# Half squares and reciprocal norms as 128x8 tiles turned by TensorE and spread by DMA within SBUF

**Trace summary.** One profiled execution on the slowest core, in us unless ns is written; L12 is line 12 of the kernel. 1 busy time (PEld: TensorE's weight loads), 2 busy tenths in 40 slices (PEclk: granted clock), 3 DMA queues, 4 the chain that ended last, 5 costly groups with the idle time before them and its releaser, 6 DMA issues.

```text
span 186.7 us, 2806 instructions; the slowest of 8 cores (183.5 to 186.7 us)
## 1 busy us (share of the span) xinstructions
PE 178.6 (96%) x1044; PEld 97.7 (52%) x1044; DVE 139.4 (75%) x259; ACT 71.9 (39%) x129; POOL 89.7 (48%) x109
## 2 busy tenths in 40 slices
PE   7699999999999999999999999999999999999980
PEld 3344444444444599645664554545564764444570
DVE  0377797997872139997998969889959999967132
ACT  0200964932922203023217135162425437565440
POOL 2000994724000000125498746458547987998621
PEclk9999999999999999999999999999999999999997
DMA  3994999970000000000000321205962202120221
GB/s 86 252 304 131 194 370 285 327 304 0 2 4 0 0 0 4 4 0 2 0 0 4 49 49 28 57 4 60 298 169 51 46 14 70 30 97 4 112 112 56
DMA packets 13468, 16.68 MB, mean 89 GB/s; under 512 B 8336, under 2 KB 8592, under 8 KB 13328
## 3 DMA queue, kind: packets, MB, share of 16 engines
q1 hardware_dynamic: 11552, 12.32, 23.0%
q10 hardware_dynamic: 1904, 4.19, 7.9%
HBM read 12.58 MB, written 2.10 MB: 79 GB/s over the span
## 4 chain that ended last, share of the span: by engine, by line
PE 65%; DVE 19%; DMA 9%; issue 3%; ACT 1%; POOLq 0%; DVEq 0%; POOL 0%; ACTq 0%
PE banks L418 24%; PE banks L456 16%; PE banks L525 10%; PE banks L549 9%; DMA wg<-k_row 6%; PE banks L573 6%; DMA xT<-xT 3%; DVE low_l L1085 2%; DVE k_row L1065 2%; DVE low_l L1077 2%; DVE sq L971 1%; DVE wvo L876 1%; DVE xs L1098 1%; DVE a_row L1055 1%; DVE total L1045 1%
## 5 line engine op out<-in xcount | busy, mean ns | idle before, releaser
L456 PE MATMUL banks<-zg 128*128 128x128 f16 (+3 forms) x216 | 25.0, 272 | 0.0
L456 PE MATMUL banks<-zl 128*128 128x128 f16 (+3 forms) x216 | 24.9, 272 | 0.0
L418 PE MATMUL banks<-wvo,xs 128*128 128x512 f16 x96 | 22.0, 379 | 0.1
L525 PE MATMUL banks<-vo,wl 128*128 128x512 f16 x96 | 21.7, 379 | 0.0
L525 PE MATMUL banks<-vo,wg 128*128 128x512 f16 (+1 forms) x120 | 21.6, 336 | 0.0
L418 PE MATMUL banks<-xs,wg 128*128 128x512 f16 x96 | 21.0, 379 | 0.0
L456 PEld LDWEIGHTS banks<-zl 128*128 128x128 f16 x216 | 16.3, 98 | 8.1
L456 PEld LDWEIGHTS banks<-zg 128*128 128x128 f16 x216 | 16.4, 100 | 7.2
L1275 POOL TENSOR_TENSOR norm<-sq,half 128x8 f32<-128x8 f32 x1 | 1.7, 1667 | 34.0 <-DVE sq L971 34.0
L549 PE MATMUL banks<-xT,low_l 128*128 128x512 f32 x32 | 16.1, 660 | 1.4 <-DMA xT<-xT 1.4
L525 PEld LDWEIGHTS banks<-vo,wg 128*128 128x128 f16 x120 | 11.7, 98 | 8.3 <-issue 0.2
(11 more groups left out here) (153 smaller groups left out, 318.8 us busy)
## 6 DMA issues: line engine op xcount, KB each, us to landing
mask<-adj SPq DMA_DIRECT2D x1, 4096.0 KB, 22.2
xs<-x ACTq DMA_DIRECT2D x1, 2048.0 KB, 11.7
y<-xs SPq DMA_DIRECT2D x7, 256.0 KB, 2.0
low_l<-WlT SPq DMA_DIRECT2D x4, 256.0 KB, 8.0
xT<-xT ACTq DMA_DIRECT2D x4, 256.0 KB, 9.0
xT<-xT ACTq DMA_DIRECT2D x2, 512.0 KB, 11.5
low_l<-Wg_blocks SPq DMA_DIRECT2D x2, 512.0 KB, 6.5
low_l<-Wv SPq DMA_DIRECT2D x2, 512.0 KB, 9.6
```

The source lines that it names most:

```text
L418: last = nc.tensor.matmul(out, left(a, c), right(b, c), start=(n == 0), stop=(n == len(passes) - 1))
L456: last = nc.tensor.matmul(gram[k][:, place], z[k][:, l, c, tokens], z[k][:, r, c, others], start=(c == 0 and n == 0), stop=(c == DC - 1 an ...
L525: last = nc.tensor.matmul(out, left[:, a, j, :], vo[:, b, j, cols], start=(n == 0), stop=(n == len(passes) - 1))
```

**Timings so far.**

| what | us |
|---|---|
| time of three runs | 187.77, 213.47, 214.11 |
| median | 213.47 |
| profiled execution, its own time | 188.39 |
| profiled execution, span of the slowest core | 186.7 (cores 183.5 to 186.7) |
| busy: PE / DVE / POOL / ACT | 178.6 / 139.4 / 89.7 / 71.9 |

**Computes.**

```python
z_l = h @ W_lang.T;  z_g = h @ W_grav.T;  v = h @ W_V.T            # h = x: 1024 x 512 a core
zn  = z_l / maximum(norm(z_l), EPS)
A_l = maximum(zn @ zn.T, 0) * not_eye
sq  = sum(z_g * z_g, axis=-1)
d2  = maximum(sq + sq.T - 2 * z_g @ z_g.T, 0)
A_g = exp(-d2 / (2 * sigma**2)) * not_eye
K   = w * rownorm(A_l * adj) + (1 - w) * rownorm(A_g * adj)         # adj 1024 x 1024; rownorm divides by the row's sum
y   = layernorm(x + (K @ v) @ W_O.T)
```

**Patch.** Each 128x8 column tile is turned by one TensorE transpose into an 8x128 tile in PSUM, ScalarE copies that into eight partitions of a spare part of a_row, and SyncE issues eight transfers, each of which reads one partition's 128 values 128 times and writes them to all partitions at their place in nsq_b or rn_b. The copies by VectorE are gone. The reciprocal norms are turned after the second V tile and no longer after the first Gram row, and VectorE computes them before v_lo(0) and the diagonal distances.

```diff
@@ -130,7 +130,7 @@
         banks = ctx.enter_context(nc.psum_tensor("banks", [P, BANKS, BANK], F32))
         gram = [banks[:, b:b + 2, :].rearrange("p b n -> p (b n)") for b in GRAM_BANKS]
         proj = [banks[:, 4, :], banks[:, 5, :]]
-        row_ps = [banks[:, 6, :], banks[:, 7, :]]
+        row_ps = [banks[0:NT, 6, n * P:(n + 1) * P] for n in range(2)]
         deg_ps = banks[:, 6, 0:2]
         dinv_ps = banks[:, 6, 2:4]
         spread_ps = banks[:, 7, 0:2 * P]
@@ -203,7 +203,7 @@
         proj_ready = signal("proj_ready")
         top_spread = signal("top_spread")
         gram_ready = [signal("gram_l_ready"), signal("gram_g_ready")]
-        spread_ready = signal("spread_ready")
+        column_turned = signal("column_turned")
         deg_ready = signal("deg_ready")
         coef_spread = signal("coef_spread")
         out_ready = signal("out_ready")
@@ -228,7 +228,8 @@
         w_lo = signal("w_lo")
         proj_drained = signal("proj_drained")
         gram_drained = [signal("gram_l_drained"), signal("gram_g_drained")]
-        spread_read = signal("spread_read")
+        column_copied = signal("column_copied")
+        column_spread = [signal("nsq_spread"), signal("rn_spread")]
         sq_ready = signal("sq_ready")
         nsq_ready = signal("nsq_ready")
         rn_ready = signal("rn_ready")
@@ -264,6 +265,8 @@
 
         uneven = a_row[:, 0, 0:P]
 
+        as_rows = [a_row[0:NT, 1, BANK + n * P:BANK + (n + 1) * P] for n in range(2)]
+
         def flat(t, axes):
             return t[:].rearrange(axes)
 
@@ -364,6 +367,16 @@
             sp.dma_start(lsig[:], log_sigma.broadcast_to([P, 1])).then_inc(scalars_loaded, DMA)
             sp.dma_start(mask[:], adj).then_inc(mask_loaded, DMA)
 
+            def spread(n, to):
+
+                sp.wait_ge(column_copied, n + 1)
+                for t in range(NT):
+                    sp.dma_start(to[:, t * P:(t + 1) * P],
+                                 as_rows[n][t:t + 1, :].unsqueeze(1).broadcast_to([1, P, P])).then_inc(column_spread[n], DMA)
+
+            spread(0, nsq_b)
+            spread(1, rn_b)
+
             def turn(i, part):
 
                 sp.wait_ge((k_hi_ready, k_lo_ready)[part], i + 1)
@@ -436,17 +449,13 @@
                              lambda a, d: wvo[:, a, d, :], proj_ready, right_part=pieces_of[WVO][0] if t == 0 else None,
                              between=between)
 
-            def spread(n, column, ready):
+            def turn_columns(n, column, ready):
 
                 pe.wait_ge(ready, 1)
                 if n > 0:
 
-                    pe.wait_ge(spread_read, HALVES * n)
-                for h in range(HALVES):
-                    for t in range(BANK // P):
-                        col = column[:, h * BANK // P + t:h * BANK // P + t + 1]
-                        last = nc.tensor.transpose(row_ps[h][:, t * P:(t + 1) * P], col.broadcast_to([P, P]), ident[:])
-                    last.then_inc(spread_ready, 1)
+                    pe.wait_ge(column_copied, n)
+                nc.tensor.transpose(row_ps[n], column[:], ident[:]).then_inc(column_turned, 1)
 
             def gram_passes(pieces, tokens, k):
 
@@ -483,7 +492,7 @@
 
                     pe.wait_ge(low_l_diag_ready, 1)
                     pe.wait_ge(low_g_ready, 1)
-                    pe.wait_ge(spread_read, 2 * HALVES)
+                    pe.wait_ge(column_copied, 2)
                 else:
 
                     for k in (L, G):
@@ -624,11 +633,12 @@
             pe.wait_ge(proj_drained, ZS)
             diagonal(G)
             diagonal(L)
-            spread(0, nsq, nsq_ready)
-            for t in range(V_FIRST):
-                v_job(t)
+            turn_columns(0, nsq, nsq_ready)
+            v_job(0)
+            v_job(1)
+            turn_columns(1, rn, rn_ready)
+            v_job(2)
             gram_row(0, G)
-            spread(1, rn, rn_ready)
             for i in range(NT):
                 def spreading(n, passes):
 
@@ -711,6 +721,10 @@
                 act.wait_ge(proj_ready, SETUP + t + 1)
                 nc.scalar.copy(vo[:, HI, t, :], proj[t % 2]).then_inc(proj_hi, 1)
 
+            def copy_columns(n):
+                act.wait_ge(column_turned, n + 1)
+                nc.scalar.copy(as_rows[n], row_ps[n]).then_inc(column_copied, 1)
+
             def diagonal_exponents():
 
                 act.wait_ge(gram_drained[G], 1)
@@ -782,8 +796,10 @@
 
             act.wait_ge(scale_ready, scales["wvo"])
             split_w(pieces_of[WVO][0])
+            copy_columns(0)
             v_hi(0)
             v_hi(1)
+            copy_columns(1)
             diagonal_exponents()
             v_hi(2)
             exponent(0)
@@ -970,11 +986,6 @@
                 link(nc.vector.tensor_tensor(prod, tiles(gram[k]), eye, ALU.mult))
                 return nc.vector.tensor_reduce(sq[:, k, :], prod, AX_X, ALU.add)
 
-            def unspread(n, to):
-                for h in range(HALVES):
-                    dve.wait_ge(spread_ready, HALVES * n + h + 1)
-                    nc.vector.tensor_copy(to[:, h * BANK:(h + 1) * BANK], row_ps[h]).then_inc(spread_read, 1)
-
             def v_lo(t):
 
                 dve.wait_ge(proj_hi, SETUP + t + 1)
@@ -1114,22 +1125,18 @@
             split_w(pieces_of[WVO][0])
             squares(L, a_row).then_inc(sq_ready, 1)
             low_l_diagonal()
-            unspread(0, nsq_b)
-
-            dve.wait_ge(spread_read, HALVES)
-            v_lo(0)
-            diagonal_distances()
-
             dve.wait_ge(norm_ready, 1)
             link(nc.vector.tensor_scalar(norm[:], norm[:], bc[:, 5:6], None, ALU.max))
             nc.vector.reciprocal(rn[:], norm[:]).then_inc(rn_ready, 1)
             dve.wait_ge(rn_ready, 1)
             nc.vector.tensor_scalar(floor[:, :, L], norm[:], EPS, None, ALU.mult)
+            v_lo(0)
+            dve.wait_ge(column_spread[0], DMA * NT)
+            diagonal_distances()
             v_lo(1)
             low_g_diagonal()
             v_lo(2)
             distances(0)
-            unspread(1, rn_b)
             mask_g(0)
             for i in range(NT):
                 if i < LAST:
@@ -1280,7 +1287,7 @@
                 last = nc.gpsimd.tensor_tensor(run, run, rn[:, t].unsqueeze(2).broadcast_to([P, HALF, P]), ALU.mult)
             last.then_inc(low_l_diag_ready, 1)
 
-            pool.wait_ge(spread_read, 2 * HALVES)
+            pool.wait_ge(column_spread[1], DMA * NT)
             masked_norms(0)
             accumulate(0, G)
             for i in range(NT):
```

**Predicted.** TensorE was taken as the bound. The undisturbed 187.77 us, with the first row product 0.3 to 3 us later and 0.8 us given back (-0.5 to +2.3, likeliest +0.5), gave 188.3 us, range 186.8 to 190.8.

**Outcome.** New time over old: 1.0953, so slower.

The changed kernel is slower: 205.74 us as the median of nine runs, against 200.79 us for ten of before. Those medians mix executions in which one die ran at a lower clock; among undisturbed ones they are about 205.5 against 187.7 us on average, a ratio of 1.0953 with a 95% interval of 1.0918 to 1.0988. The profiled execution took 205.57 us, its span 203.8 us.

A forecast was written before the change was run, and what follows sets the result against it.

The forecast's parts named there:

- The turn: Before the SyncE transfers: one transpose replaces each eight, and the turned half squares stand in SBUF at about 75.9 us.
- Eight issues take 4.2 to 7.4 us: SyncE queue after the turned half squares: issues at 0.52 to 0.93 us each, the last leaving at 80.1 to 83.3 us.
- Each transfer lands about 1.8 us after its issue: End of the SyncE chain: the last transfer lands like the 128 KB stores, at 81.9 to 85.1 us.
- The first product starts 0.3 to 3 us later: First row product on TensorE: after 2.24 us of distances it can start at 84.1 to 87.3 us, against 84.25 before.
- the second turn gives back 0.8: Transposes at 88.80 us on TensorE's path: removing seven of eight saves about 0.8 of 1.04 us.
- The reciprocal norms arrive by 88 to 91 us, in time: Same transfer road from about 82 us: they land before GpSimd's product that began at 91.4 us, off the path.
- The strongest way to the other side: Transfers reading one partition 128 times last 4 us longer than stores: 192.5 us; slower by over 2% had chance 0.13.

**Why the prediction was wrong.**

The prediction was 188.3 us in a range of 186.8 to 190.8, with a chance of 0.13 for slower by over 2%. The changed kernel took about 205.5 us, 1.0953 times the kernel before (1.0918 to 1.0988).

The main cause: every one of the sixteen 64 KB transfers reads one SBUF partition 128 times, and from there the DMA engines got about 26 GB/s. Eight of them took 20 us (75.3 to 95.4 us) before nsq_b, the half squares on all partitions, was complete. VectorE waited 14.5 us for it, TensorE 13.9 us for VectorE. With the same transfers read from all 128 partitions, the kernel took 187.15 us in its profiled execution and 0.9989 times the kernel before.

- **The turn (one transpose of a 128x8 column) and its copy are cheap, and the turned half squares stand in SBUF at about 75.9 us.** Right: 0.27 us on TensorE, 0.26 us on ScalarE, first issue at 75.27 us.
- **Eight issues take 4.2 to 7.4 us.** Wrong: 13.38 us. The issue as such was sized well: with the source spread over all partitions an issue took 0.59 us and the last of eight left 4.3 us after the first. In the changed kernel the first three took 0.6 us too, and then the queue took a new one only about as fast as the transfers went, mostly one in 2.5 us.
- **Each transfer lands about 1.8 us after its issue, as a store of 128 KB does.** This is the step that failed. It took the price of a transfer from bytes and issues alone, from stores that read 128 partitions. The median from issue to landing was 9.2 us here, and 1.9 us once as many bytes were read from 128 partitions. One transfer of 512 KB in pieces of 4 KB from one partition took 21.5 us, so neither the number of pieces nor their size was to blame. The Trainium skill, on its page "SBUF — State Buffer", section "Door 1: The DMA port swizzle", gives 27.6 GB/s as measured (at 1 MiB) for partitions 0 to 3, which share one port. This trace agrees: 27 GB/s from 76.5 to 84.5 us, while by the bytes moved the source was among partitions 0 to 3, and 66 GB/s for 1.8 us where it passed from 3 to 4. By the 27.6 GB/s 512 KB would be an estimated 19 us; the trace has 20, issue and landing included.
- **The first product starts 0.3 to 3 us later, of which the second turn gives back 0.8.** The give-back was right (0.87 us of transposes gone between the two Gram rows). The start was 13.4 us later. What the prediction left out beside it: in the pause the granted clock of TensorE fell (0.50, which is 1.2 GHz, from 92 to 101 us; 1.00 there before), and the first Gram row took 6.97 instead of 4.70 us. The Trainium skill says on "TensorE: Matmul & The Clock Gate", section "What's actually happening", that the slow level is the default and activity releases it, and this trace agrees: TensorE was at work again from 97.64 us, and the clock stood at 1.00 from 105 to 112 us.
- **The reciprocal norms arrive by 88 to 91 us, in time.** Wrong for the same reason: 111.7 us, behind the first eight transfers. With the reciprocal norms alone sent by the transfers they still took 20 us, and the kernel 1.0488 times the time before (1.0398 to 1.0578). In the changed kernel the delay grew from 14.8 us at the first Gram row of L to 17.1 us at the end, but with the half squares alone sent by the transfers the kernel was as slow as with both, 1.0944 (1.0851 to 1.1036), and its median core 1.2 to 1.5 us quicker: behind the wait for nsq_b the second wait was worth little.
- **The strongest way to the other side, as the prediction put it.** It named this very mechanism, transfers that read one partition 128 times, but sized it at 4 us and gave slower a chance of 0.13. The size was invented: no row of before shows a read from one SBUF partition, so the range had to be wider.

What the trace of before could not tell is the rate of such a read. What it did tell, and the prediction used, is how little slack there is: the diagonal distances ended 0.5 us before TensorE wanted them. So a late nsq_b went to TensorE almost in full: VectorE waited 14.5 us, and the first Gram row started 13.4 us later.

Left open: what exactly the reads share. The rate rose, to 66 GB/s the first time, only where the source passed between partitions 0 to 3 and partitions 4 to 7, and stayed at 23 to 28 GB/s within either four; with the half squares alone sent by the transfers it rose the same way, to 57 GB/s from 85.5 to 87.5 us, with 27 before and 26 behind. That points to a limit of a group of four neighbours, and neither of a single partition nor of bytes that are read again and again. It is worked out from the bytes moved and not shown by a run of its own: rows placed in different groups on purpose were not tried, so how much they would win back is not known.

**What to carry to other kernels.**

A broadcast within SBUF by DMA is priced by how many partitions it reads, not only by its bytes: 512 KB took 20 us with every transfer reading a single partition, and 6.3 us with the eight issues when each read 128 partitions; the issues were then the limit. Eight transposes and two copies, 2.3 us together, were far cheaper here than a road that looked free because it used an idle queue. When an issue in a DMA queue suddenly takes 2.5 instead of 0.6 us, the queue is held up by the transfers already in flight; look at the GB/s line before counting issues.

**What the runs showed of the hardware.**

- 128 reads of the same partition went at about 26 GB/s, with pieces of 512 B and of 4 KB alike; as many bytes to the same places from 128 partitions went in bursts at about 200 GB/s.
- With sources in partitions 0 to 7 in turn, the rate rose for a moment to 66 GB/s where the source passed from partition 3 to 4, rose again where it passed from 7 back to 0, and did not rise between other neighbours (placed by the bytes moved).
- An issue on SyncE took 0.52 to 0.60 us for the half squares read from 128 partitions, and 0.57 to 0.59 us for the first three of the slow transfers; once those were in flight, mostly 2.1 to 2.75 us, and 0.6 to 1.6 us during or right after the short peaks of the rate.
- TensorE's granted clock was 0.50 from 92 to 101 us, after a pause that began at 83.8 us, and a Gram row took 6.97 instead of 4.70 us.
- Two waits in a row did not add up: about 18 and 9 us alone, 18 us together.
